# Routed attention with a small network: gate for two sequences at once, its weights loaded by ACT, its sum in two buffers, and a new order

### Which function is being tuned?

```python
# x: (32, 256, 128); 16 heads of 64, 4 key and value heads, 4 nodes, top 2
xn = layernorm(x)
q, k, v = xn @ wq, xn @ wk, xn @ wv            # k, v repeated to 16 heads
logits = (xn @ wr).reshape(B, N, H, 4)
tk_vals, tk_idx = top_k(logits, 2)
tk_w = softmax(tk_vals)
member = one_hot(tk_idx, 4).sum(-2) > 0
pos = cumsum(member, axis=2) - member          # position of a token inside its node
for n in range(4):
    qr, kr = rope(q, pos[..., n]), rope(k, pos[..., n])
    scores = where(causal & member[..., n], qr @ kr.T * 64 ** -0.5, -1e9)
    outs[n] = softmax(scores) @ v
y = (tk_w * gather(outs, tk_idx)).sum()
attn = y @ wo
# the small network, 64 gates with 16 inner units each
s = xn @ Win + bin_                            # (B, N, 64)
h = relu(s[..., None] * W1 + b1)               # (B, N, 64, 16)
ffn = ((h * W2).sum(-1) + b2) @ Wout + bout
out = x + attn + ffn
```

### What was edited?

The gate of the small network is computed for two sequences in one PSUM bank and evicted by one activation, twice instead of four times; the first of them stands in the fill. The loads of bin_, W1, b1 and W2 are issued by ACT, ahead of its work, instead of by SP, with a semaphore of their own. The six copies that split the small network's weights go from DVE to POOL. inner has two buffers, so a sequence's first product waits for the output projection two sequences back. Waits and banks of the fill are adapted. A function warm is added that nothing calls. The queues of all engines get a new order; below are its parts in the fill, and the rest of each queue is permuted by similar short steps.

```diff
-        inner = sb("inner", [128, N])
+        inner = sb("inner", [128, 2, N])
...
-        WEIGHT_LOADS = 3 + 4 * 2
+        WEIGHT_LOADS = 3 + 2
+        INNER_LOADS = 3 * 2
...
                 sp.dma_start(wv_sb[:, :], wv).then_inc(wv_landed, 16)
                 sp.dma_start(masks_bf[:, :].bitcast(fp32), consts[:, C_MASK:C_BLOCK]).then_inc(masks_in, 16)
-                for half, rows in enumerate(halves):
-                    sp.dma_start(bin_sb[rows, :], col(bin_)).then_inc(gate_in, 16)
                 for rows in halves:
-                    for dst, src in ((w1_in, W1), (b1_in, b1), (w2_in, W2), (wout_two, Wout)):
-                        sp.dma_start(dst[rows, :], src).then_inc(weights_in, 16)
+                    sp.dma_start(wout_two[rows, :], Wout).then_inc(weights_in, 16)
                 sp.dma_start(bout_in[:, :], col(bout)).then_inc(weights_in, 16)
...
-            spread_k(0, 1)
             spread_k(0, 0)
+            place_blocks()
             place(0, 0, 0)
             place(0, 1, 0)
             place(0, 2, 0)
-            place_blocks()
+            place(0, 3, 0)
             replicate(0, 1, 0)
+            spread_k(0, 1)
             replicate(0, 2, 0)
             replicate(0, 3, 0)
-            place(0, 3, 0)
+            replicate(0, 4, 0)
+            spread_k(0, 3)
+            spread_k(0, 2)
+            replicate(0, 5, 0)
             place(0, 4, 0)
-            replicate(0, 4, 0)
-            replicate(0, 5, 0)
-            spread_k(0, 2)
-            spread_k(0, 3)
+            replicate(0, 6, 0)
+            replicate(0, 7, 0)
...
-                seqs, to = (((0,), p_misc), ((1, 2), p_pt), ((3,), score_banks[3]))[part]
+                seqs, to = (((0,), p_misc), ((1, 2), p_pt), ((3,), score_banks[2]))[part]
...
-            def gate(nb):
+            def gate(g):
+
+                if g == 0:
+                    pe.wait_ge(gate_in, 16 * GATE_LOADS)
+                    pe.wait_ge(xnT_made, 2)
+                else:
+                    pe.wait_ge(frac_made, NG * 3)
+                to = (score_banks[1], p_misc)[g]
+                for n in range(2):
+                    last = mm(to[:, N * n:N * n + N], win_two[:, :, :].rearrange("p a m -> p (a m)"), xnT[:, 2 * g + n], start=True, stop=True)
+                last.then_inc(gate_mm, 1)
+
+            def values(nb, par):
 
                 if first(nb):
-                    pe.wait_ge(gate_in, 16 * GATE_LOADS)
+                    pe.wait_ge(wv_landed, 16)
+                if nb == 0:
                     pe.wait_ge(code_made, 2)
+                elif nb == 2:
+                    pe.wait_ge(sT_made, 2)
                 else:
                     pe.wait_ge(frac_made, NG * (nb + 1))
-                mm(p_misc[:, 0:256], win_two[:, :, :].rearrange("p a m -> p (a m)"), xnT[:, nb], start=True, stop=True).then_inc(gate_mm, 1)
...
+                if first(nb) and t == 1:
+                    pe.wait_ge(sT_made, 1)
+                if first(nb) and t == 2:
+                    pe.wait_ge(xnT_made, 3)
                 if first(nb) and t == 3:
-                    pe.wait_ge(xnT_made, 3)
+                    pe.wait_ge(pair_frac_made, 1)
...
-                    features, weights = (inner[:, :], wout_two[:, :]) if n == 0 else (yT[:, par, n - 1, :], wo_sb[:, n - 1, :])
+                    features, weights = (inner[:, par], wout_two[:, :]) if n == 0 else (yT[:, par, n - 1, :], wo_sb[:, n - 1, :])
...
+            def warm(count):
+
+                for _ in range(count):
+                    mm(score_banks[3][:, 0:128], ones_bf[:, :], ones_bf[:, :], start=True, stop=True)
...
             project_k(0, 0)
             transpose_x(1)
             transpose_x(2)
+            project_q(0, 0, 0)
+            logits(1)
             positions(0)
-            logits(1)
             codes(0, 0)
+            gate(0)
             transpose_positions(0, p_exp)
             turn_pair()
             turn(0, 0, score_banks[0])
             turn(0, 1, score_banks[1])
-            project_q(0, 0, 0)
             turn(0, 2, score_banks[2])
+            turn(0, 3, p_exp)
             positions(1)
-            turn(0, 3, score_banks[3])
-            gate(0)
+            values(0, 0)
...
-                for half in range(2):
+                for half, rows in enumerate((slice(0, HALF), slice(HALF, 128))):
                     act.dma_start(win_two[:, half, :], Win).then_inc(gate_in, 16)
+                    act.dma_start(bin_sb[rows, :], bin_.rearrange("(m o) -> m o", o=1)).then_inc(gate_in, 16)
+
+            def load_inner():
+
+                for rows in (slice(0, HALF), slice(HALF, 128)):
+                    for dst, src in ((w1_in, W1), (b1_in, b1), (w2_in, W2)):
+                        act.dma_start(dst[rows, :], src).then_inc(inner_in, 16)
...
-            def keep_gate(nb, par):
-
-                act.wait_ge(gate_mm, nb + 1)
-                wait(act, relu_made, HC * (nb - 1))
-                fn(sT[:, par], p_misc[:, 0:256], ACT.Identity, bias=bin_sb[:, 0:1]).then_inc(sT_made, 1)
+            def keep_gate(g):
+
+                act.wait_ge(gate_mm, g + 1)
+                wait(act, relu_made, 2 * HC * g)
+                fn(sT[:, :, :].rearrange("p a n -> p (a n)"), (score_banks[1], p_misc)[g][:, :], ACT.Identity, bias=bin_sb[:, 0:1]).then_inc(sT_made, 1)
...
-                    act.wait_ge(sT_made, b + 1)
+                    act.wait_ge(sT_made, b // 2 + 1)
...
+            load_inner()
             load_gates()
-            turn_weights(0)
             root(0)
             keep_xT(0)
             keep_logits(0)
             root(1)
+            turn_weights(0)
+            turn_weights(1)
+            keep_k(0, 0)
             keep_xT(1)
             keep_xT(2)
-            turn_weights(1)
             slot_exps(0)
-            keep_k(0, 0)
             keep_logits(1)
+            keep_codes(0, 0)
+            keep_gate(0)
+            keep_positions(0, p_exp)
+            relu(0, 0, 0)
+            relu(0, 0, 1)
+            keep_whole(0, 0, score_banks[0], first_wholes[0])
+            keep_pair()
             load_sine()
-            keep_positions(0, p_exp)
-            keep_codes(0, 0)
-            keep_pair()
-            keep_whole(0, 0, score_banks[0], first_wholes[0])
-            keep_whole(0, 1, score_banks[1], first_wholes[1])
             trig_pair()
             absolutes(0, 0, 0)
+            keep_whole(0, 1, score_banks[1], first_wholes[1])
             trig(0, 0, False)
+            keep_values(0, 0)
             keep_whole(0, 2, score_banks[2], first_wholes[2])
-            keep_whole(0, 3, score_banks[3], first_wholes[3])
-            keep_gate(0, 0)
-            relu(0, 0, 0)
+            relu(0, 0, 2)
+            keep_whole(0, 3, p_exp, first_wholes[3])
+            keep_codes(1, 1)
+            relu(0, 0, 3)
             absolutes(0, 0, 1)
+            keep_positions(1)
             absolutes(0, 0, 2)
             absolutes(0, 0, 3)
             trig(0, 0, True)
-            keep_values(0, 0)
+            keep_whole(1, 0)
+            relu(0, 0, 4)
+            relu(0, 0, 5)
             keep_later(0, 0, 0)
-            relu(0, 0, 1)
-            relu(0, 0, 2)
             keep_later(0, 0, 1)
-            relu(0, 0, 3)
-            keep_codes(1, 1)
-            relu(0, 0, 4)
-            keep_later(0, 0, 2)
-            keep_positions(1)
-            keep_later(0, 1, 0)
-            keep_whole(1, 0)
-            exps(0, 0, 1)
-            keep_later(0, 1, 1)
-            exps(0, 0, 0)
-            exps(0, 1, 0)
-            keep_whole(1, 1)
-            keep_k(0, 1)
-            keep_later(0, 1, 2)
             absolutes(1, 1, 0)
             trig(1, 1, False)
+            keep_whole(1, 1)
+            relu(0, 0, 6)
+            keep_later(0, 0, 2)
+            keep_later(0, 1, 0)
+            slot_exps(1)
+            exps(0, 0, 0)
+            keep_later(0, 1, 1)
+            exps(0, 0, 1)
+            keep_later(0, 1, 2)
+            exps(0, 1, 0)
+            keep_k(0, 1)
+            keep_whole(1, 2)
+            keep_later(0, 2, 0)
             exps(0, 1, 1)
-            keep_later(0, 2, 0)
-            keep_later(0, 2, 1)
-            relu(0, 0, 5)
             exps(0, 2, 0)
             exps(0, 3, 0)
+            keep_probsT(0, 0)
+            keep_later(0, 2, 1)
             keep_later(0, 2, 2)
...
-            def split_gate_weights():
-
-                dve.wait_ge(weights_in, 16 * WEIGHT_LOADS)
-                for half in range(2):
-                    rows = slice(64 * half, 64 * half + 64)
-                    for dst, src in ((w1_sb, w1_in), (b1_sb, b1_in), (w2_sb, w2_in)):
-                        last = nc.vector.tensor_copy(dst[rows, :], src[rows, :].rearrange("p (c h) -> p c h", h=2)[:, :, half])
-                last.then_inc(ffn_step, 1)
...
             route(0, 8)
             route(0, 9)
+            route(0, 10)
             route(0, 14)
-            route(0, 10)
+            route(0, 15)
```

(209 more changed lines are left out.)

1130 lines of the change are left out of this document (532 added, 598 removed).

### Where does the old version spend its time?

One profiled execution on the slowest core, in us unless ns is written; L12 is line 12 of the kernel. 1 busy time (PEld: TensorE's weight loads), 2 busy tenths in 40 slices (PEclk: granted clock), 3 DMA queues, 4 the chain that ended last, 5 costly groups with the idle time before them and its releaser, 6 DMA issues.

```text
span 311.1 us, 6962 instructions; the slowest of 8 cores (309.5 to 311.1 us)
## 1 busy us (share of the span) xinstructions
PE 271.9 (87%) x1976; PEld 169.5 (54%) x1976; DVE 277.0 (89%) x691; ACT 274.9 (88%) x820; POOL 249.6 (80%) x285
## 2 busy tenths in 40 slices
PE   0477768698999999799999999999999999999874
PEld 0254445455566555466755565656755566656452
DVE  5699999879989999899789999999699998899971
ACT  2359879889999999899999999999999999898971
POOL 0000387989899999969999999999999999999950
PEclk9999999989999999999999999999999999999997
DMA  5423355433354444311633343353430173300000
GB/s 132 120 68 75 71 124 115 110 72 71 90 118 105 94 106 112 72 41 34 140 71 70 71 106 87 90 118 84 93 75 3 29 179 71 73 18 3 11 10 17
DMA packets 14698, 24.47 MB, mean 79 GB/s; under 512 B 4308, under 2 KB 8148, under 8 KB 14660
## 3 DMA queue, kind: packets, MB, share of 16 engines
q1 hardware_dynamic: 14228, 23.93, 33.3%
q10 hardware_dynamic: 432, 0.10, 0.1%
HBM read 2.52 MB, written 0.52 MB: 10 GB/s over the span
## 4 chain that ended last, share of the span: by engine, by line
DVE 23%; PE 20%; ACT 20%; POOL 18%; issue 14%; DMA 2%; SPq 1%; ACTq 0%; POOLq 0%; DVEq 0%
POOL rot L266 6%; POOL scaled L2344 5%; POOL prod_k L256 4%; PE p_sum L588 4%; PE p_alt L588 4%; ACT later L1082 4%; DVE prod_q L1648 3%; DVE merged L1660 3%; ACT exp L1098 3%; DMA x_res<-in_L_attn_x_dram 2%; PE p_pt L609 2%; DVE neg_max L1668 2%; ACT exp L1100 2%; PE p_pt L620 2%; ACT p_exp L1098 2%
## 5 line engine op out<-in xcount | busy, mean ns | idle before, releaser
L2344 POOL TENSOR_SCALAR scaled<-exp,recip,wslot 128x128 f32<-128x128 f32 (+1 forms) x128 | 63.1, 507 | 12.9 <-DVE recip L1676 12.3
L256 POOL TENSOR_TENSOR prod_k<-kept_k,pair_cs 128x1024 f32<-128x1024 f32 x30 | 71.0, 2366 | 1.6 <-POOL rot L266 1.5
L266 POOL TENSOR_TENSOR rot<-prod_q 128x512 f32<-128x512 f32 x32 | 41.9, 1308 | 37.2 <-DVE prod_q L1648 37.1
L1668 DVE TENSOR_REDUCE neg_max<-merged 128x4 f32<-128x1024 f32 x64 | 59.8, 945 | 0.7
L588 PE MATMUL p_sum<-rot 64*128 64x512 f32 (+1 forms) x256 | 54.6, 525 | 6.0 <-DVE merged L1660 4.4
L588 PE MATMUL p_alt<-rot 64*128 64x512 f32 (+1 forms) x256 | 53.7, 517 | 1.6 <-DVE merged L1660 1.5
L1648 DVE TENSOR_TENSOR prod_q<-p_qk,pair_cs 128x1024 f32<-128x1024 f32 x32 | 38.9, 1216 | 1.1 <-issue 0.7
L266 POOL TENSOR_TENSOR rot<-prod_k 128x512 f32<-128x512 f32 x31 | 39.6, 1279 | 0.1
L609 PE MATMUL p_pt<-ident,probs 128*128 128x128 f32 x192 | 33.5, 283 | 4.4 <-DVE yT L1640 2.9
L1660 DVE TENSOR_TENSOR merged<-p_sum,later 128x512 f32<-128x512 f32 x48 | 32.8, 683 | 3.5 <-ACT later L1082 3.3
L1660 DVE TENSOR_TENSOR merged<-p_alt,later 128x512 f32<-128x512 f32 x48 | 32.8, 683 | 3.4 <-ACT later L1082 3.0
(11 more groups left out here) (192 smaller groups left out, 610.5 us busy)
## 6 DMA issues: line engine op xcount, KB each, us to landing
pair_cs<-cs SPq DMA_DIRECT2D x124, 128.0 KB, 2.3
kept_k<-both_k SPq DMA_DIRECT2D x32, 128.0 KB, 2.3
pair_code<-code SPq DMA_DIRECT2D x64, 8.0 KB
wq_sb<-in_L_attn_wq_dram SPq DMA_DIRECT2D x1, 512.0 KB, 6.8
wo_sb<-in_L_attn_wo_dram SPq DMA_DIRECT2D x1, 512.0 KB, 5.8
out_dram<-x_res SPq DMA_DIRECT2D x4, 128.0 KB, 2.1
x_res<-in_L_attn_x_dram SPq DMA_DIRECT2D x1, 384.0 KB, 7.6
freqs_bf<-shape_constants SPq DMA_DIRECT2D x1, 240.0 KB, 6.0
```

The costliest lines, as they stand in the source:

```text
L256: tt(prod_k[:, :, :].rearrange("p c (s i) -> p c s i", s=2), kept_k[:, kv % 2].rearrange("p c (o i) -> p c o i", o=1).broadcast_to([128, 2 ...
L266: tt(rot[:, hp % 4, what], parts[:, 0], parts[:, 1], mybir.AluOpType.add).then_inc(rot_made, 1)
L1668: nc.vector.tensor_reduce(neg_max[:, m, to], merged[:, m, cols].rearrange("p (a j) -> p a j", a=4), AX.X, ALU.max, negate=True).then_inc(m ...
L2344: ts(scaled[:, r, cols], exp0[:, r, cols], recip0[:, r, n:n + 1], wslot[:, b, n, g, 0:1], ALU.mult, ALU.mult).then_inc(scaled_made, 1)
```

### What were the times without the change?

| what | value |
|---|---|
| time, median of 3 runs | 313.53 us (313.0 to 313.65) |
| time of the profiled execution | 312.87 us |
| span in the trace, slowest core | 311.1 us (cores: 309.5 to 311.1) |
| DVE busy | 277.0 us, 89% of the span |
| ACT busy | 274.9 us, 88% |
| PE busy | 271.9 us, 87% |
| POOL busy | 249.6 us, 80% |
| chain that ended last | DVE 23%, PE 20%, ACT 20%, POOL 18%, issue 14% |

### Did it help?

Run time went down by 1.6%.

The changed kernel took 308.67 us (median of 4 runs, 308.4 to 308.78) against 313.59 us. The ratio is 0.984, with a 95% interval from 0.9822 to 0.9858, so the change is worth 4.9 us. The profiled execution took 308.4 us, with a span of 306.6 us on its slowest core against 311.1 us. On the mean of the eight cores the span is 306.1 us against 310.2 us.

What follows compares the result with a forecast made beforehand. All four engines were taken as nearly full behind the fill, with PE's 9.4 us of idle time bounding the gain. Two thirds of the 4 us that ACT and POOL each get back gave 313.5 - 2.7 = 310.8 us, range 307.3 to 314.5.

Steps and rivals of the forecast that it cites:

- work taken off ACT and POOL: ACT loses three table loads, 3.85 us; POOL's first product and five sums leave the full part after the fill, 4.3 us.
- the share of the saved time that reaches the end: Whole run: two thirds of the 4 us that ACT and POOL each get back, 2.7 us, since the savings overlap.
- the sum: The forecast's arithmetic for the whole run: 313.5 - 2.7 = 310.8 us.
- The bound by PE: From 68 to 300 us, PE's 9.4 us of idle time bounds both larger savings.
- at most some tenths later: In the fill, ACT's eight more transfer issues delay the first normalisation by at most some tenths of a microsecond.
- Later first exponentials: At the end of the fill, the first exponentials may start later, behind relus and sines of sequence 1; no size given.
- The risk named for the other side: In the fill, POOL's sums and ACT's relus wait for each other: scores 3 us later, about 315 us; chance of slower 0.20.

### Why was the prediction right, and where its steps missed?

The forecast was 310.8 us, 2.7 us less, with a range from 307.3 to 314.5 us; 308.67 us was measured. Direction and mechanism held, the size was taken too small, and one step on the fill was wrong.

**Main cause: work taken off ACT and POOL.** The change dropped three table loads on ACT and moved six small operations of POOL into the fill. Putting a sine load and an exponential load back into the changed kernel at about 60 us made it 312.63 us (+4.0). Putting POOL's product and five sums back behind the fill, with no other engine seen waiting for them, made it 311.13 us (+2.5). Both together made it 313.61 us, which is 4.9 us over 308.67 us and 0.998 of the kernel before (0.9962 to 0.9998). So these two account for nearly the whole gain: 1.4 of 1.6% by the ratios. The other things that the change saves (the third load ahead of the square root, two gate evictions, six copies on DVE) and the new order by itself are left with about 0.2%, less the loss in the fill that is told below. None of them was tested alone.

**The size: the share of the saved time that reaches the end.** The prediction took two thirds of the 4 us of ACT and of POOL, 2.7 us in all, since the two overlap. They do overlap (4.0 + 2.5 alone, 4.9 together), but each alone was worth about what the sum gave to both, and the swap was worth more than its instructions: 2.8 us of loads and a sine of one column cost 4.0 us. With the swap back, DVE waited 2.71 us for exponentials and PE 2.46 us for a merge on the traced core, and PE's granted clock was then 0.71 and 0.86 in two stretches of 4 us (1.00 is the higher of its two levels, 0.50 the lower). Four matrix products of the changed kernel took 1.13 us at the higher level (at 58.38 us) and 2.08 us at the lower one (at 44.12 us). On the three cores where the clock did not fall the swap cost 3.0 us, on the five others 4.1 us. So the term that was too small is this share: the sum gave 2.7 us, and the runs show 4.9 us, with 3.0 to 4.1 us of it for the swap alone. The kernel before lost its clock behind its own swap too (0.59 from 62 to 66 us on the traced core, after PE had idled for 2.48 us), but on three of eight cores, and there it cost 0.6 us. After the change the clock is 1.00 from 56 us on, on all cores.

The Trainium skill, "ScalarE: Activation LUTs", in the section "What ACT_TABLE_LOAD costs", gives 1283 ns for a load and about 1380 ns of drain with it, 2.66 us for every switch. The trace agrees on the load (1283 ns each) but shows no drain beside it: the load at 60.24 us starts 0.02 us behind the end of the activation ahead of it, and is followed by its own activation at 61.53 us. The measurement decides, and what a switch cost beyond its load came from the engines behind it.

**The bound by PE.** The prediction read PE's 9.4 us of idle time from 68 to 300 us as what limits the gain. The right stretch starts earlier. PE's idle time fell by only 1.6 us from 68 to 300 us, but by 2.5 us from 56 to 68 us, where PE became busy for all of the 12 us. From 60 to 140 us PE was busy for 72.6 us before and 76.2 us after, ACT for 76.8 and 79.4 us. The changed kernel had evicted 20 groups of transposed probabilities by 140 us, the kernel before 18; behind 140 us both do the same number. The hole at 58 to 66 us lay mostly ahead of the window that the prediction read.

**The fill: "at most some tenths later" was wrong.** The first square root came 2.1 us later (11.10 against 8.98 us; 1.7 us in the mean of the cores). The prediction gave each transfer's issue the 0.6 to 1.1 us that it had on SP, but one issue of the bias column took 2.88 us on ACT. That did not come with this transfer: on six of the eight cores it took 0.7 to 1.4 us, and the issue behind it, of the gate's weights, 1.2 to 2.5 us. The delay was not free either. With the two bias loads back on SP the square root came at 8.48 us on the traced core, the statistics of the other sequences then waited 2.28 us for their input, and the time was 307.4 us (0.9793 of the kernel before, against 0.984). In the mean of the cores the table load ahead of the first exponentials started 0.8 us earlier and the span was 0.8 us shorter. So the sum lacked a loss of about 1 us, and its too small gain hid that. The middle of the forecast came closer than its terms were.

**Later first exponentials: right, and paid for.** They started 6.0 us later (55.41 against 49.41 us). Relus and sines ahead of them are part of it, and PE ran at a granted clock of 0.75 from 40 to 56 us; how the 6.0 us divide was not measured. They were not absorbed by idle time: the bias loads show that what the fill gets longer reaches the end. The changed kernel is ahead because it took 10.0 us less from the table load ahead of the first exponentials on (252.5 against 262.5 us in the mean of the cores), for a fill that is 5.9 us longer. Work that moved from one side of that load to the other, as the first sines of sequence 1 did, is in both numbers.

**The risk named for the other side** was two queues waiting for each other in the fill: first scores 3 us later, and about 315 us. The first scores did come later, by 7.7 us (44.12 against 36.37 us on PE), and the time still fell, so the price was wrong. The wait was not the one named: POOL was not late with the second pair's rotation but idled 4.83 us ahead of it, for products of DVE. The kind of risk is real all the same. When POOL's sums stood too late in its queue, a relu in ACT's waited 4.38 us for one of 0.72 us, and the kernel took 316.6 us where a better place gave 311.13 us.

**The order was needed, but is not the gain.** The kernel before with only its sine swap moved ahead of the first exponentials took 317.8 us. PE waited 3.7 us for keys that were evicted behind them, and ACT then 4.5 us for probabilities. So this saving fails in the old order, and the new order without the saved work gains 0.2% at most. Whether the new order behind 60 us is better than the old one for this fill stays open: kernels joined from both took 325 to 328 us, with waits at the joint (8.3 us on PE in one) that hide the answer. The two traces give no sign of it behind 140 us (PE 156.4 and 156.1 us busy of 160).

### What carries over to other kernels?

When all engines are over 90% busy, look for a table switch in the middle of work that others wait for, and price it by what it does behind it: here 2.8 us of switch cost 3.0 us where PE's clock held and 4.1 us where PE idled and then ran at the lower clock. Move such work, and small sums of an idle engine, into the fill even if the first result comes later; a fill that was 6 us late at the first exponentials still ended 4.9 us ahead. But keep the fill short otherwise: 0.8 us less of it was 0.8 us less in the end. Lay out all queues anew with the move, since the same one in the old order cost 4.2 us, and sums placed somewhat later in POOL's queue cost 5.5 us.

Read more than the traced core. One mark that every core has, here a table load, cuts a run in two, and cores with and without a lower clock then price that clock.

### What did the runs show of the hardware?

One issue of a transfer of a 64-row column took 2.88 us on ACT on the traced core, where its twin took 0.50 us and both together 2.17 us on SP. It seems to be the stretch from about 6 to 9 us that was slow, and not this transfer. On core 1 the same issue took 0.79 us and the next one on ACT, of the gate's weights, 2.46 us; SP's two issues of output weights took 1.98 to 3.26 us on the eight cores in that stretch, and most other transfers took 0.4 to 0.7 us each. The cause is open.

In the fill of the changed kernel PE idled 3.33 us at 28 to 31 us and shorter pieces after that (1.70 and 2.30 us), and its granted clock was 0.50 from 32 to 48 us:

```profile
32.00:36.00 4.00, 2.31 (x11) 1.43 (x9) 4.00 (x6) 4.00 (x8) 0.36 (x1) 0.50 0.00 1
36.00:40.00 4.00, 1.46 (x6) 0.88 (x5) 3.96 (x8) 3.16 (x7) 3.84 (x6) 0.50 0.81 186
40.00:44.00 4.00, 2.84 (x12) 1.62 (x12) 3.97 (x9) 2.52 (x4) 0.36 (x1) 0.50 0.05 12
44.00:48.00 4.00, 3.88 (x14) 1.76 (x16) 3.97 (x6) 3.79 (x6) 1.66 (x2) 0.50 0.22 50
```

All eight cores have 0.50 from 32 to 40 us. In the kernel before it was 1.00 there on two cores and 0.60 to 0.81 on the six others. Over the whole span the mean clock is 0.970 to 0.976 after the change and 0.983 to 0.995 before it. The changed kernel is faster in spite of that.
